# Top-k attention: the score matmuls issued in portions between the turning products, and half of the first tile's mask moved to GpSimd

### Which function is being tuned?

```python
Q = (x_text @ Wq).reshape(Bb, Tt, H, DH)
K = (x_vision @ Wk).reshape(Bb, Gg, H, DH)
scores = jnp.einsum('bthd,bghd->bhtg', Q, K) / np.sqrt(DH).astype(np.float32)
scores = jnp.where(vision_mask[:, None, None, :], scores, -jnp.inf)
topv, topi = jax.lax.top_k(scores, K_TOP)          # K_TOP = 32
probs = jax.nn.softmax(topv, axis=-1)
attn = jnp.zeros_like(scores).at[bi, hi, ti, topi].set(probs)
attn_mean = attn.mean(axis=1)
V = x_vision @ Wv
c_t = jnp.einsum('btg,bgd->btd', attn_mean, V)
```

### What does the change do?

TensorE's program now issues the three score matmuls of tile 0 one at a time: one ahead of the turning products, one behind the first third of them and one behind the second third. Of tile 1's three, two follow the last third, and the third comes behind the product with the context rows, ahead of the queries. On the masking side, columns 750 to 1,499 of tile 0 go from VectorE's one fused instruction to two GpSimd instructions, ahead of those of tile 1, with a semaphore of their own that TensorE, ScalarE and VectorE wait for. Two small VectorE instructions with a constant operand (the negation of two numbers a row, and the comparison of the counts) become tensor_tensor instructions against small constant tiles.

```diff
@@ -1729,6 +1729,7 @@
     CAND = 8 * PARTS
     COUNT = float((TOP - 1) - (NK - TOP))
     KB = CH // S
+    MINE = NK // 2
     with ExitStack() as st:
         cx = Context(k, st)
         wkm = k.sb(st, "wk_heads", [D, H, DA])
@@ -1745,6 +1746,8 @@
         rc = k.sb(st, "recip", [R, 2, 2])
         count_row = k.sb(st, "count_row", [1, 2, 2, R])
         bad = k.sb(st, "row_bad", [1, 2, R])
+        minus = k.sb(st, "minus_one", [R, 2])
+        right = k.sb(st, "right_count", [1, 1, 1])
         bad_int = k.sb(st, "any_bad_int", [1, 2], I32)
         join = k.sb(st, "join", [R, S])
         joinn = k.sb(st, "join_norm", [R, 2, 2, S])
@@ -1752,12 +1755,12 @@
         names = ("join_in", "ones_set", "heads_split", "ctx_t_in0", "ctx_t_in1", "ctx_r_in0", "ctx_r_in1",
                  "qp_ready", "qp_moved", "scores_ready", "scores_moved", "top_found", "counted", "count_in0",
                  "count_in1", "exp_done", "decided", "sum_done", "probs_ready0", "probs_ready1", "join_ready", "am_ready",
-                 "am_moved", "cm_ready", "cm_moved", "own_s", "exact_s", "pool_turns", "sp_turns", "masked")
+                 "am_moved", "cm_ready", "cm_moved", "own_s", "exact_s", "pool_turns", "sp_turns", "masked", "probs_rest")
         with signals(nc, *names) as (join_in, ones_set, heads_split, ctx_t_in0, ctx_t_in1, ctx_r_in0, ctx_r_in1,
                                      qp_ready, qp_moved, scores_ready, scores_moved, top_found, counted, count_in0,
                                      count_in1, exp_done, decided, sum_done, probs_ready0, probs_ready1, join_ready, am_ready,
                                      am_moved, cm_ready, cm_moved, own_s, exact_s, pool_turns,
-                                     sp_turns, masked), nc.Block() as block:
+                                     sp_turns, masked, probs_rest), nc.Block() as block:
             ctx_t_in, ctx_r_in, count_in = (ctx_t_in0, ctx_t_in1), (ctx_r_in0, ctx_r_in1), (count_in0, count_in1)
             probs_ready = (probs_ready0, probs_ready1)
 
@@ -1817,6 +1820,10 @@
                 pool.wait_ge(heads_split, 1)
 
                 pool.memset(qp[DC:DA, :, :], 1.0).then_inc(ones_set, 1)
+                pool.wait_ge(ones_set, 1)
+                pool.memset(minus[:, :], -1.0).then_inc(ones_set, 1)
+                pool.wait_ge(ones_set, 2)
+                pool.memset(right[:, :, :], COUNT).then_inc(ones_set, 1)
 
                 own_pool = Chain(pool, masked)
 
@@ -1825,6 +1832,9 @@
                     pool.wait_ge(decided, b + 1)
                     pool.wait_ge(exp_done, b * 2 + 2)
                     pool.sem_inc(pool_turns, 1)
+                    own_pool(pool.tensor_scalar(sc[:, par, 0, MINE:], sc[:, par, 0, MINE:], threshold(par, 0), None, ALU.is_ge))
+                    own_pool(pool.tensor_tensor(ex[:, par, 0, MINE:], ex[:, par, 0, MINE:], sc[:, par, 0, MINE:], ALU.mult))
+                    pool.sem_inc(probs_rest, 1)
                     own_pool(pool.tensor_scalar(sc[:, par, 1, :], sc[:, par, 1, :], threshold(par, 1), None, ALU.is_ge))
                     pool.tensor_tensor(ex[:, par, 1, :], ex[:, par, 1, :], sc[:, par, 1, :],
                                        ALU.mult).then_inc(probs_ready[1], 1)
@@ -1840,30 +1850,36 @@
                                        stop=True)
                     mm.then_inc(qp_ready, 1)
 
-                def scores(b, t, par, loaded):
+                def score(b, t, par, c):
+                    mm = pe.matmul(k.bank(3 * t + c, 0, K3, p1=R), qp[:, par, t * R:(t + 1) * R],
+                                   cx.t[:, par, c * K3:(c + 1) * K3], start=True, stop=True)
+                    if c == 2:
+                        mm.then_inc(scores_ready, 1)
+
+                def scores_may(b, t, par, loaded):
                     pe.wait_ge(ctx_t_in[par], loaded)
                     pe.wait_ge(qp_moved, b + 1)
                     if since(b, 1):
                         pe.wait_ge(scores_moved, b * 2 + (t - 1))
-                    for c in range(3):
-                        mm = pe.matmul(k.bank(3 * t + c, 0, K3, p1=R), qp[:, par, t * R:(t + 1) * R],
-                                       cx.t[:, par, c * K3:(c + 1) * K3], start=True, stop=True)
-                    mm.then_inc(scores_ready, 1)
-
-                def means(b, par, made):
+
+                def means_may(b, made):
                     for t in range(2):
                         pe.wait_ge(probs_ready[t], b + 1)
+                    pe.wait_ge(probs_rest, b + 1)
                     pe.wait_ge(join_ready, b + 1)
 
                     pe.wait_ge(qp_moved, made)
                     if since(b, 1):
                         pe.wait_ge(cm_moved, b)
-                    for n in range(KT):
+
+                def means(b, par, part):
+                    for n in range(4 * part, 4 * part + 4):
                         for t in range(2):
                             mm = pe.matmul(k.bank(6 + n // KB, (n % KB) * S, (n % KB + 1) * S, p1=KW),
                                            ex[:, par, t, n * KW:(n + 1) * KW], joinn[:, par, t, :], start=(t == 0),
                                            stop=(t == 1))
-                    mm.then_inc(am_ready, 1)
+                    if part == 2:
+                        mm.then_inc(am_ready, 1)
 
                 def context_means(b, par, loaded):
                     pe.wait_ge(ctx_r_in[par], loaded)
@@ -1876,13 +1892,23 @@
                 def body(i, par, b):
                     coming = i * 32 + 32 if par == 0 else i * 32 + 64
                     if ahead(b, 1):
-                        scores(b + 1, 0, 1 - par, coming)
+                        scores_may(b + 1, 0, 1 - par, coming)
+                        score(b + 1, 0, 1 - par, 0)
                     if since(b, 2):
-                        means(b - 2, par, (b + 2) if ahead(b, 1) else NB)
+                        means_may(b - 2, (b + 2) if ahead(b, 1) else NB)
+                    for part in range(3):
+                        if since(b, 2):
+                            means(b - 2, par, part)
+                        if ahead(b, 1) and part < 2:
+                            score(b + 1, 0, 1 - par, part + 1)
                     if ahead(b, 1):
-                        scores(b + 1, 1, 1 - par, coming)
+                        scores_may(b + 1, 1, 1 - par, coming)
+                        score(b + 1, 1, 1 - par, 0)
+                        score(b + 1, 1, 1 - par, 1)
                     if since(b, 2):
                         context_means(b - 2, par, i * 32)
+                    if ahead(b, 1):
+                        score(b + 1, 1, 1 - par, 2)
                     if ahead(b, 2):
                         queries(b + 2, par)
 
@@ -1890,11 +1916,15 @@
                 pe.wait_ge(ones_set, 1)
                 queries(0, 0)
                 queries(1, 1)
-                scores(0, 0, 0, 32)
-                scores(0, 1, 0, 32)
+                for t in range(2):
+                    scores_may(0, t, 0, 32)
+                    for c in range(3):
+                        score(0, t, 0, c)
                 over_pairs(pe, body)
                 for b in (NB - 2, NB - 1):
-                    means(b, b % 2, NB)
+                    means_may(b, NB)
+                    for part in range(3):
+                        means(b, b % 2, part)
                     context_means(b, b % 2, NB // 2 * 32)
 
             @block.scalar
@@ -1910,6 +1940,8 @@
 
                     if since(b, 2):
                         act.wait_ge(probs_ready[t], b - 1)
+                        if t == 0:
+                            act.wait_ge(probs_rest, b - 1)
                     act.copy(sc[:, par, t, :].rearrange("p (a n) -> p a n", a=3),
                              k.ps[0:R, 3 * t:3 * t + 3, 0:K3]).then_inc(scores_moved, 1)
 
@@ -1979,6 +2011,7 @@
                 own = Chain(dve, own_s)
                 exact_own = Chain(dve, exact_s)
                 dve.wait_ge(join_in, 16)
+                dve.wait_ge(ones_set, 3)
 
                 def rounds(own_, src, spare, best, last):
 
@@ -1993,20 +2026,23 @@
 
                     if since(b, 2):
                         dve.wait_ge(probs_ready[t], b - 1)
+                        if t == 0:
+                            dve.wait_ge(probs_rest, b - 1)
                     dve.memset(totals[:, par, t, :], 0.0)
                     for c in range(PARTS):
                         mx = dve.max(cand[:, 8 * c:8 * c + 8], sc[:, par, t, c * PK:(c + 1) * PK])
                     own(mx)
                     best = top[:, par, t, :]
                     rounds(own, cand[:, :], cand[:, :], best, False)
-                    dve.tensor_scalar(neg[:, par, t, :], best[:, 0:TOP:TOP - 1], -1.0, None,
+                    dve.tensor_tensor(neg[:, par, t, :], best[:, 0:TOP:TOP - 1], minus[:, :],
                                       ALU.mult).then_inc(top_found, 1)
 
                 def decide(b, par):
 
```

(7 more changed lines are left out.)

### What did one profiled run look like?

The page is one execution under the profiler, slowest core; times in us unless marked ns, Lnnn a source line. Parts: engine busy times, 40 slices in busy tenths (PEclk is TensorE's granted clock), DMA queues, the critical chain, the costliest instruction groups (busy, mean ns, idle before and its releaser), DMA issues. The chain is left out here.

```text
span 5246.7 us, 78802 instructions
## 1 busy us (share of the span) xinstructions
PE 4481.9 (85%) x26254; PEld 3078.8 (59%) x26254; DVE 2778.9 (53%) x6350; ACT 2040.8 (39%) x3390; POOL 716.6 (14%) x667
## 2 busy tenths in 40 slices
PE   6998872489799979689899999999999967776798
PEld 2666661244577755355477777777777644443465
DVE  4777877512655532399355555555555445443543
ACT  4554530234434334421333333333333344444433
POOL 0443440000200000166000000000000011110200
PEclk7676765789799989899899999999999988888899
DMA  1121210011033311000100000000000000000154
GB/s 49 54 58 49 62 36 0 1 56 40 2 94 88 84 46 62 12 1 1 29 19 26 22 22 26 18 26 22 22 26 18 10 7 6 6 6 4 27 153 113
DMA packets 56522, 183.87 MB, mean 35 GB/s; under 512 B 19770, under 2 KB 21629, under 8 KB 56269
## 3 DMA queue, kind: packets, MB, share of 16 engines
q1 hardware_dynamic: 56397, 182.32, 12.1%
HBM read 181.03 MB, written 1.22 MB: 35 GB/s over the span
## 5 line engine op out<-in xcount | busy, mean ns | idle before, releaser
L824 PE MATMUL ps<-ctx_r,probs_t 125*128 125x97 f32 (+2 forms) x7680 | 874.7, 270 | 18.4 <-DVE probs_t L955 18.4
L792 PE MATMUL ps<-ctx_t,q_ctx 97*128 97x500 f32 (+2 forms) x1920 | 875.7, 592 | 8.1 <-ACT probs L895 4.7
L824 PEld LDWEIGHTS ps<-ctx_r,probs_t 125*128 125x128 f32 (+2 forms) x7680 | 842.8, 183 | 26.6 <-DVE probs_t L955 23.5
L945 DVE TENSOR_REDUCE max_parts<-ps 128x1 f32<-128x500 f32 (+2 forms) x960 | 649.5, 677 | 313.5 <-PE ps L792 293.2
L888 ACT COPY probs_t<-ps 125x512 f32<-125x512 f32 (+2 forms) x640 | 324.6, 553 | 1162.0 <-PE ps L805 1159.5
L805 PEld LDWEIGHTS ps<-ident,probs 128*125 128x125 f32 (+2 forms) x3840 | 468.9, 188 | 158.9 <-issue 158.9
L792 PEld LDWEIGHTS ps<-ctx_t,q_ctx 97*128 97x128 f32 (+2 forms) x1920 | 340.7, 183 | 374.7 <-issue 359.0
L895 ACT ACTIVATE probs<-ps,neg_max 128x1500 f32<-128x1500 f32 (+2 forms) x320 | 486.5, 1520 | 79.4 <-DVE neg_max L948 79.4
L805 PE MATMUL ps<-ident,probs 128*125 128x128 f32 (+2 forms) x3840 | 474.4, 273 | 0.0
L1849 PE MATMUL ps<-ctx_t,q_ctx 97*112 97x500 f32 x384 | 258.3, 830 | 72.9 <-ACT scores L1913 64.1
L760 POOL TENSOR_TENSOR q_masked<-work,heads 128x224 f32<-128x224 f32 (+1 forms) x64 | 71.8, 1123 | 1776.2 <-PE ps L781 1776.0
(11 more groups left out here) (381 smaller groups left out, 6167.8 us busy)
## 6 DMA issues: line engine op xcount, KB each, us to landing
ctx_t<-in_ctx_t SPq DMA_DIRECT2D x128, 562.5 KB, 4.2
ctx_r<-in_ctx_r SPq DMA_DIRECT2D x128, 509.2 KB
gate_rows<-gates_l SPq DMA_DIRECT2D x16, 896.0 KB, 5.3
ctx_r<-in_ctx_r SPq DMA_DIRECT2D x128, 59.1 KB
expert_w<-in_L0f_e SPq DMA_DIRECT2D x9, 514.5 KB, 3.4
expert_w<-in_L1f_e SPq DMA_DIRECT2D x8, 514.5 KB, 3.6
enc_ff<-in_L2f_ff SPq DMA_DIRECT2D x4, 514.5 KB, 3.2
count_row<-totals SPq DMA_DIRECT2D x64, 0.4 KB, 1.9
```

The costliest lines, as they stand in the source:

```text
L792: pe.matmul(k.bank(c, 0, K3, p1=RT), qp[:, par, t * RT:(t + 1) * RT], cx.t[:, par, c * K3:(c + 1) * K3], start=True, stop=True).then_inc(s ...
L824: mm = pe.matmul(k.bank(SUM_BANK, 0, DA, p1=RT), pt[:, pb, kt, :], cx.r[:, cpar, kt, :], start=(kt == 0), stop=(kt == KT - 1))
L945: own(dve.tensor_reduce(mxp[:, pb, c:c + 1], k.bank(c, 0, K3, p1=RT), AX.X, ALU.max))
```

### How fast was the old version?

| | before |
|---|---|
| median of three runs | 5245.59 us (5236.64 to 5261.05) |
| the profiled execution | 5248.68 us, span in the profile 5246.7 us |
| busy, share of the whole span | PE 85%, PEld 59%, DVE 53%, ACT 39%, POOL 14% |
| turning products (L1863), PE | 128.8 to 787.4 us of the span, 1536 records, 263.3 us busy, mean 355 ns (214 to 452) |
| score matmuls (L1849), PE | 384 records, 258.3 us busy, mean 830 ns |
| 110 to 790 us of the span, busy | PE 596.3, PEld 447.9, DVE 514.1, ACT 331.7, POOL 285.2 us |

### Faster or slower?

Change in run time: +3.7%.

The changed kernel takes 5441.12 us (median of four runs, 5438.73 to 5444.52) against 5241.11 us for the kernel before, a ratio of 1.0374 with a 95% interval of 1.0346 to 1.0403. It is slower by about 200 us. The profiled execution has a span of 5436.4 us, 189.7 us above the 5246.7 us of before.

A forecast was written before the change was run, and what follows sets the result against it. The prediction took TensorE to set the attention's pace, with its clock deciding. It added about 110 us, mostly 104 us from 28 slower batches, to 5246 us and forecast 5355 us, range 5140 to 5430.

The forecast's parts named there:

- TensorE sets the pace, and its clock decides: In the attention: TensorE busy 91.3 of 100 us at mean clock 0.70; VectorE's saving helps only if the clock is high.
- The clock will come back less often: In the attention: both dense score stretches are cut, tile 1's leaving two matmuls together, 3.5 us at half rate.
- A batch will take about 25 us: Attention batches between 123 and 719 us: 25 us each instead of 21.3, adding 28 x 3.7 = 104 us.
- At 27.2 us I had priced 165 us: Attention batches, extreme case: the clock always at half rate, 27.2 us a batch, adding 165 us over 28 batches.
- VectorE's batch falls by 2.6 us: VectorE in the attention: from 18.0 to about 15.4 us, about 0.9 from the halved mask, 1.7 from the negation's wait.
- GpSimd's mask rises to about 13.5 us a batch and still fits: GpSimd in the attention: its batch rises from 8.9 to about 13.5 us and still fits.
- The strongest way to the other side: Attention: mixed matmuls hold the clock high, batches take 16 to 17 us, total 5115 us; chance of faster 0.28.

### Why the direction was right and the size was not

In each batch TensorE runs six wide score matmuls of 500 columns (three for each of two tiles), 24 narrow turning products (which turn and average the masked exponentials), the product with the context rows, and the queries. A dense stretch below is a tile's three score matmuls back to back.

The main cause of the 200 us is TensorE's clock in the top-k attention, and the new order of its matmuls is what lowers it. With the new order alone, masks as before, the kernel took 5420 us against 5247 (ratio 1.0334); with the new masks alone it took 5279 (1.0063). The two excesses, 173 and 32 us, add up to about the whole, 5441 against 5241. TensorE ran at a mean of 0.70 of 2.4 GHz between 300 and 400 us of the span before, and at 0.50, its lower level of 1.2 GHz, after; a batch went from 20.8 us on average (644.8 us over 31 batches) to 26.7 (827.2 over 31), and in nearly all of the attention it is exactly 27.2.

Point by point:

- *TensorE sets the pace, and its clock decides.* Right. It was busy 91.3 of 100 us before and 93.2 after, with an idle time of 1.74 us a batch in both, and no matmul was added or taken away.
- *The clock will come back less often, as the dense stretches of score matmuls are cut.* Right in direction. At the product with the context rows the clock had come back in 25 of 32 batches; after the change in 2 of 32.
- *A batch will take about 25 us, which adds 28 x 3.7 = 104 us.* This is the step that failed. I took 25 us as a mixture of batches with and without a rise, without a row for how often it would rise. The runs show that batches do not draw their luck one by one: in the changed kernel the clock had not come back in any of the first nineteen, nearly all of them 27.2 us long, and the average was 26.7. At 27.2 us I had priced 165 us, and the new order alone cost 173. So the right term was on paper, as an extreme, and the forecast of 5355 us (range 5140 to 5430) used the milder one. The new order alone, 5420 us, would still have been inside that range; the masks, which I had put at no cost, took the kernel past its end.
- *VectorE's batch falls by 2.6 us, 1.7 of them because the small negation no longer waits for GpSimd.* The wait was read rightly, but the new instruction still waits. Before, the negation took 1.87 us and ended at 515.41, 0.03 us behind GpSimd's product (512.03 + 3.35 = 515.38), and it did so in all 31 batches where the two met. After the change it is another kind of instruction, falls beside GpSimd's comparison of tile 1, takes 1.82 us, and ends at 226.51, 3.26 us behind the start of that comparison (223.25), again the same in every batch. VectorE saved 0.78 us in the mask, 0.05 in the negation, and lost 0.11 in the comparison of the counts.
- *GpSimd's mask rises to about 13.5 us a batch and still fits.* The length was near, that it fits was wrong. It takes 12.4 us instead of 8.95, and in batches that follow one at full rate its last product now ends after TensorE is ready. The masks alone cost 32 us; about half of it is seen in such waits.
- *The strongest way to the other side, that mixed score matmuls and turning products hold the clock high, 5115 us.* No run showed it (and the range, from 5140 us, did not reach down to it). In the run with the new order alone the clock was 0.50 from 300 to 400 us.

Why the clock comes back so seldom is shown in part. On top of the change, putting back the dense stretch of tile 1, 5.3 us in every batch, gave 5420 us; putting back that of tile 0 gave 5406. The kernel before has both stretches, about 15 us apart when it is slow. Adding 0.7 to 1.2 us of useless query matmuls to each batch of the first of these kernels made it faster, 5381 us, and the clock then came back in 25 of 32 batches instead of 6. The same matmuls added to the whole change left it slow (5471 us, 6 of 32), so it is not the added work by itself that raises the clock. I conclude that beside the dense stretch it matters when it comes: with batches of 27.18 us the stretch missed the moment again and again, with 23.93 us it met it. The rises themselves came 23.89 us apart, each 0.08 us earlier in its stretch than the last. The Trainium skill, in "TensorE: Matmul & The Clock Gate", Part 1, says that the activity of TensorE is watched in a free-running way that does not start anew with a kernel. This trace agrees with that, as the rise drifts against the program and cuts the stretch from 5.08 to 4.67 us over eleven batches. That the whole change stayed slow with the added work fits a stretch of two matmuls being too short to be met often, but its batches of 28.5 us also fail in rows. How much is length and how much step stays open.

### What carries over to other kernels?

Before matmuls are spread out to fill gaps, look at what TensorE runs when its clock rises in the trace: here, in the rises of the attention, in all eight traces, four to six records of wide score matmuls stood together at or just ahead of the rise, and ten microseconds of turning products, which keep the engine just as busy, raised it in none. Keep such runs whole, and more than one to a loop if you can, for a loop of constant length can miss the moment in pass after pass; the equal lengths of passes in a row (27.20, 27.20, ...) are the sign of it. And where an instruction waits for another engine, do not count its time as saved because another kind of instruction takes its place: look in the new trace whether that one still waits.

### What did the runs show of the hardware that I had not expected?

A kernel with more work was faster: 5381 us against 5420, with the query matmuls issued twice, as the clock then rose in 25 of 32 batches instead of 6.

GpSimd's tensor_scalar is held up while VectorE's fused mask runs. Rows of the kernel before:

```profile
503.52 0.17 DVE L2002 TENSOR_SCALAR neg_ends<-top 112x2 f32<-112x2 f32 x1
506.23 1.78 DVE L2025 SCALAR_TENSOR_TENSOR exps<-scores,top,exps 112x1500 f32<-112x1500 f32 x1 [1.86 <-issue]
506.43 5.52 POOL L1828 TENSOR_SCALAR scores<-scores,top 112x1500 f32<-112x1500 f32 x1 [9.05 <-DVEq L2023]
```

On 112x1500 it took 5.52 us, starting at 506.43 while the mask ran until 508.01. After the change one of that size starts when the mask is over and takes 4.07 us. Half a tile, 2.03 us by an estimate from that rate, takes 2.83 when the mask runs beside it for 0.81 us (218.36 to 219.17). In both cases the surplus, 1.5 and 0.8 us, is about the time of overlap, 1.58 and 0.81; GpSimd's tensor_tensor kept its 3.35 us beside VectorE's searches.

The same happens the other way round. VectorE's negation of two numbers a row takes 0.17 us when GpSimd is idle (503.52), and 1.7 to 1.9 us when it falls beside a masking instruction of GpSimd; over all eight kernels every long one falls so, and no short one does; the first batch's negation of tile 1, which finds GpSimd idle, is short like those of tile 0. The moment of its end belongs to GpSimd: beside GpSimd's product it ends some 0.02 us behind it, beside GpSimd's comparison 3.26 us behind that one's start, even where it began 0.08 us later than usual and so took only 1.74 us (at 141.43 of the changed kernel, the comparison at 139.90). It does so as a tensor_scalar and as a tensor_tensor. VectorE's searches keep their means of 0.22 us (112x75) and 0.33 us (112x160) beside the same GpSimd instructions.
